# Head-value gating moved from VectorE to ScalarE and GpSimd, with later preparation of the next image

### What does this kernel compute?

```python
gray  = einsum('bchw,c->bhw', x, (0.2989, 0.587, 0.114))
edges = conv(gray, scharr)                        # two 3x3 filters
h     = abs(edges).sum(axis=1) / 2

xn = layernorm(h)
q, k, v = xn @ Wq, xn @ Wk, xn @ Wv               # 16 heads of 64; 4 memory keys and values put ahead
dots = 10 * einsum(l2norm(q), l2norm(k))
dots = einsum('hg,bgij->bhij', W_pre_th, dots)    # heads mixed, causal mask
keep the 64 largest of each row; attn = softmax(dots)
attn = einsum('hg,bgij->bhij', W_post_th, attn)
o = (attn @ v) * head_scale * sigmoid(xn @ Wg + bg)
h = h + o @ Wo
h = h + relu(layernorm(h) @ w1 + b1) @ w2 + b2
```

### Which lines change?

ScalarE copies the four banks of head values as they are to SBUF and GpSimd multiplies them by the gates there. A new GpSimd step, `gate_one`, adds one to all gates ahead of that. Two semaphores are added: TensorE waits for the gated heads before the projection, ScalarE before it overwrites the gates. In the tables the steps move: in middle images gray goes from slot 0 to slot 2, the two edge filters from slots 2 and 3 to 3 and 4, moments and norm1 from slot 4 to 5, gates 1 to 3 later in slots 4 and 5, and v from slots 0, 1 and 2 (units 0; 1 to 3; 4) to 0, 1 and 2 (units 0; 1 and 2; 3 and 4). In the last image the four gatings are no longer spread over slots 0 to 2. For the last two half images, `own_values`, VectorE gates as before, with the wait on the gates raised to that of all images.

```diff
--- before.py
+++ after.py
@@ -43,7 +43,7 @@
     6: (("cur", "softmax"), ("cur", "keep_h"), ("cur", "v", 1, 3)),
     7: (("next", "gray"), ("cur", "softmax"), ("cur", "v", 3, 5)),
     8: (("cur", "softmax"), ("cur", "gate", 0, 1), ("next", "edges", 0, 1), ("cur", "gate", 1, 2), ("next", "edges", 1, 2),
-        ("cur", "gate", 2, 4), ("next", "moments"), ("next", "norm1")),
+        ("cur", "gate", 2, 4), ("next", "moments"), ("next", "norm1"), ("cur", "gate_one")),
     9: (("cur", "softmax"), ("next", "xn_t"), ("next", "q", 0, 2)),
     10: (("cur", "softmax"), ("next", "q", 2, 4), ("next", "k", 0, 1)),
     11: (("next", "sum_q"), ("cur", "softmax"), ("next", "k", 1, 2), ("next", "turn_q"), ("next", "k", 2, 4),
@@ -57,14 +57,14 @@
 }
 
 SCHEDULE = {
-    0: (("prev", "values", 0, 3), ("cur", "softmax"), ("prev", "values", 3, 4), ("prev", "gate_heads", 0, 3),
-        ("prev", "move_h"), ("prev", "gate_heads", 3, 4), ("next", "load_x"), ("cur", "v", 0, 1), ("next", "gray")),
-    1: (("cur", "v", 1, 4), ("cur", "softmax"), ("cur", "keep_h")),
-    2: (("cur", "softmax"), ("cur", "v", 4, 5), ("next", "edges", 0, 1)),
-    3: (("cur", "softmax"), ("next", "edges", 1, 2)),
-    4: (("cur", "gate", 0, 1), ("cur", "softmax"), ("next", "moments"), ("cur", "gate", 1, 2), ("next", "norm1"),
-        ("cur", "gate", 2, 4), ("next", "xn_t")),
-    5: (("cur", "softmax"),),
+    0: (("prev", "values", 0, 3), ("cur", "softmax"), ("prev", "values", 3, 4), ("prev", "gate_heads", 0, 4),
+        ("next", "load_x"), ("cur", "v", 0, 1)),
+    1: (("cur", "softmax"), ("prev", "move_h"), ("cur", "v", 1, 3), ("cur", "keep_h")),
+    2: (("cur", "softmax"), ("cur", "v", 3, 5), ("next", "gray")),
+    3: (("cur", "softmax"), ("next", "edges", 0, 1)),
+    4: (("cur", "gate", 0, 1), ("cur", "softmax"), ("next", "edges", 1, 2), ("cur", "gate", 1, 2)),
+    5: (("cur", "softmax"), ("next", "moments"), ("next", "norm1"), ("cur", "gate", 2, 4), ("next", "xn_t"),
+        ("cur", "gate_one")),
     6: (("prev", "project"), ("cur", "softmax")),
     7: (("cur", "softmax"), ("next", "q", 0, 1)),
     8: (("prev", "add_project"), ("next", "q", 1, 3), ("cur", "softmax"), ("prev", "norm2"), ("next", "q", 3, 4)),
@@ -80,10 +80,10 @@
 }
 
 LAST_SCHEDULE = {
-    0: (("prev", "values", 0, 1), ("prev", "gate_heads", 0, 1), ("prev", "values", 1, 2),
-        ("prev", "gate_heads", 1, 2), ("cur", "softmax"), ("prev", "values", 2, 4), ("cur", "v", 0, 1)),
-    1: (("prev", "gate_heads", 2, 3), ("cur", "softmax")),
-    2: (("cur", "softmax"), ("prev", "move_h"), ("prev", "gate_heads", 3, 4)),
+    0: (("prev", "values", 0, 3), ("cur", "softmax"), ("prev", "values", 3, 4), ("prev", "gate_heads", 0, 4),
+        ("cur", "v", 0, 1)),
+    1: (("cur", "softmax"),),
+    2: (("cur", "softmax"), ("prev", "move_h")),
     3: (("cur", "keep_h"), ("cur", "gate", 0, 1), ("cur", "softmax")),
     4: (("cur", "softmax"), ("cur", "gate", 1, 2), ("cur", "v", 1, 2), ("cur", "gate", 2, 3), ("cur", "v", 2, 4)),
     5: (("cur", "softmax"),),
@@ -330,6 +330,8 @@
         dots_ready = sem("dots_ready")
         mem_v_here = sem("mem_v_here")
         gates_ready = sem("gates_ready")
+        heads_copied = sem("heads_copied")
+        heads_gated = sem("heads_gated")
         xn2_done = sem("xn2_done")
         h_kept = sem("h_kept")
         h_moved = sem("h_moved")
@@ -696,6 +698,16 @@
                     pool.wait_ge(xn2_done, tally(xn2_done))
                     chain(pool.tensor_tensor(h_new[:, lo], h_new[:, lo], b2_sb[:], ALU.add))
                     pool.sem_inc(own_mid_ready, 1)
+                if step == "gate_one":
+
+                    pool.wait_ge(gates_ready, tally(gates_ready))
+                    chain(pool.tensor_scalar(gate_t[:], gate_t[:], 1.0, 1.0, ALU.add, ALU.mult))
+                if step == "gate_heads":
+                    for g in range(lo, hi):
+                        fs = slice(2 * g, 2 * g + 2)
+
+                        pool.wait_ge(heads_copied, tally(heads_copied))
+                        pool.tensor_tensor(heads_t[:, fs, :], heads_t[:, fs, :], gate_t[:, fs, :], ALU.mult).then_inc(heads_gated, 1)
                 if step == "norm2":
                     normalise_prepare(1)
                 if step == "move_h":
@@ -835,11 +847,11 @@
                                 h = 2 * f + e
                                 o = ps[DH * e:DH * e + DH, N * (f % 2) + i0:N * (f % 2) + N]
                                 mm = pe.matmul(o, vals[:, DH * h:DH * h + DH], pt[:, h, :], start=(n == 0), stop=(n == 2))
-                    mm.then_inc(pe_dve[BANK[u]], 1)
+                    mm.then_inc(pe_act[BANK[u]], 1)
 
             def project():
-                for g in range(FT // 2):
-                    copied(f"values.{g}")
+
+                pe.wait_ge(heads_gated, tally(heads_gated, FT // 2))
                 ps = take_bank("project")
                 for t in range(TT):
                     for f in range(FT):
@@ -1338,7 +1350,14 @@
                         act.sem_inc(bank_free[BANK[u]], 1)
                         act.dma_start(v_sb[0:MEM, 0, :].rearrange("m (h d) -> m h d", h=H),
                                       mem_v.rearrange("h m d -> m h d")).then_inc(mem_v_here, 16)
+                if step == "gate_heads":
+                    for g in range(lo, hi):
+                        u = f"values.{g}"
+                        both(act.copy(heads_t[:, 2 * g:2 * g + 2], halves(full(u))), u, heads_copied)
                 if step == "gate":
+                    if lo == 0 and i:
+
+                        act.wait_ge(heads_gated, tally(heads_gated, FT // 2))
                     for n in range(lo, hi):
                         u = f"gate.{n}"
                         ps = full(u)
@@ -1559,18 +1578,6 @@
                     dve.bn_aggr(mv[:, w, t, :], stats[:, t, :]).then_inc(mv_ready, 1)
 
 
-            def gate_heads(lo, hi):
-                for g in range(lo, hi):
-                    u = f"values.{g}"
-                    ps = full(u)
-                    fs = slice(2 * g, 2 * g + 2)
-                    if g == 0:
-
-                        dve.wait_ge(gates_ready, tally(gates_ready))
-                    dve.scalar_tensor_tensor(out=heads_t[:, fs, :], in0=gate_t[:, fs, :], scalar=1.0,
-                                             in1=ps[:].rearrange("p (f n) -> p f n", n=N), op0=ALU.add, op1=ALU.mult
-                                             ).then_inc(bank_free[BANK[u]], 1)
-
             def background(step, i, lo=0, hi=1):
                 own = slice(P * lo, P * lo + P)
                 if step == "mem_norms":
@@ -1612,7 +1619,7 @@
                         fs = slice(FT // 2 * n, FT // 2 * (n + 1))
                         if lo == 0 and n == 0:
 
-                            dve.wait_ge(gates_ready, tally(gates_ready))
+                            dve.wait_ge(gates_ready, tally(gates_ready, B))
                         dve.scalar_tensor_tensor(out=heads_t[:, fs, own], in0=gate_t[:, fs, own], scalar=1.0,
                                                  in1=ps[:].rearrange("p (f n) -> p f n", n=P), op0=ALU.add, op1=ALU.mult
                                                  ).then_inc(bank_free[BANK[u]], 1)
@@ -1645,8 +1652,6 @@
                     dve.wait_ge(dve_step, tally(dve_step))
                     dve.sem_inc(bank_free[BANK[step]], 1)
                     dve.sem_inc(out_ready, 1)
-                if step == "gate_heads":
-                    gate_heads(lo, hi)
                 if step == "add_project":
                     ps = full("project")
```

### Where does the old version spend its time?

One profiled execution on the slowest core, in us unless ns is written; L12 is line 12 of the kernel. 1 busy time (PEld: TensorE's weight loads), 2 busy tenths in 40 slices (PEclk: granted clock), 3 DMA queues, 4 the chain that ended last, 5 costly groups with the idle time before them and its releaser, 6 DMA issues. The chain is left out here.

```text
span 556.3 us, 9981 instructions; the slowest of 8 cores (545.4 to 556.3 us)
## 1 busy us (share of the span) xinstructions
PE 470.9 (85%) x2604; PEld 341.0 (61%) x2604; DVE 444.5 (80%) x2282; ACT 291.8 (52%) x947; POOL 181.4 (33%) x359
## 2 busy tenths in 40 slices
PE   6865878979777999898689998988799697878986
PEld 5644753658554546786567656856686455556866
DVE  3327715989989598989998699999998999899721
ACT  3332684447766146667675266576971565444301
POOL 6352333321735133126711423228420312321000
PEclk9995977989865599899889999999899799688998
DMA  6941013101011301111011311111111102200000
GB/s 205 273 143 21 7 26 93 29 12 22 4 19 24 77 5 28 29 22 19 11 20 23 97 19 22 27 22 22 19 26 36 21 13 32 41 8 0 21 11 11
DMA packets 26441, 21.70 MB, mean 39 GB/s; under 512 B 9540, under 2 KB 25092, under 8 KB 26384
## 3 DMA queue, kind: packets, MB, share of 16 engines
q1 hardware_dynamic: 22280, 15.69, 14.6%
q10 hardware_dynamic: 4104, 5.37, 3.0%
HBM read 10.83 MB, written 1.05 MB: 21 GB/s over the span
## 5 line engine op out<-in xcount | busy, mean ns | idle before, releaser
L1508 DVE MAX8 cut<-work 128x8 f32<-128x132 f32 (+20 forms) x588 | 171.8, 333 | 0.4
L1502 DVE MATCH_REPLACE8 work<-cut,work 128x132 f32<-128x132 f32 (+20 forms) x492 | 159.3, 331 | 0.0
L629 POOL TENSOR_TENSOR scores<-scores,future 128x8 f32<-128x8 f32 x128 | 24.8, 216 | 214.1 <-ACTq L1173 212.7
L805 PE MATMUL pt_ps<-mix_n,probs 128*128 128x128 f32 (+15 forms) x400 | 72.0, 306 | 21.5 <-ACT mix_n L1197 21.4
L805 PEld LDWEIGHTS pt_ps<-mix_n,probs 128*128 128x128 f32 (+15 forms) x400 | 48.5, 167 | 51.3 <-ACT mix_n L1197 33.1
L1197 ACT ACTIVATE mix_n<-post_mix,inv_total 128x128 f32<-128x128 f32 x128 | 44.3, 395 | 47.4 <-DVE inv_total L1534 38.8
L1211 ACT COPY pt<-pt_ps 128x128 f32<-128x128 f32 (+16 forms) x196 | 40.6, 264 | 46.8 <-PE pt_ps L805 44.0
L790 PE MATMUL score_ps<-by_row,pre_mix 128*128 128x232 f32 (+16 forms) x136 | 52.6, 479 | 12.6 <-POOL by_row L642 12.3
L642 POOL TENSOR_TENSOR by_row<-by_row,k_rows 128x512 f32<-128x512 f32 (+13 forms) x64 | 49.7, 776 | 30.3 <-DMA by_row<-dots 30.2
L893 PE MATMUL bank<-k_t,q_t 64*128 64x132 f32 (+1 forms) x256 | 44.0, 426 | 12.5 <-ACT wide L1375 5.7
L1188 ACT ACTIVATE probs<-scores,neg_max 128x132 f32<-128x132 f32 (+27 forms) x128 | 46.3, 397 | 1.4 <-ACT scores L1165 0.3
(11 more groups left out here) (188 smaller groups left out, 818.0 us busy)
## 6 DMA issues: line engine op xcount, KB each, us to landing
x_in<-in_x_dram ACTq DMA_DIRECT2D x3, 768.0 KB, 7.4
w_sb<-in_L_ffn_w_dram SPq DMA_DIRECT2D x2, 1024.0 KB, 15.1
by_row<-dots SPq DMA_DIRECT2D x8, 130.0 KB
wq_sb<-in_L_attn_Wq_dram ACTq DMA_DIRECT2D x1, 1024.0 KB, 12.0
wk_sb<-in_L_attn_Wk_dram ACTq DMA_DIRECT2D x1, 1024.0 KB, 14.1
wv_sb<-in_L_attn_Wv_dram SPq DMA_DIRECT2D x1, 1024.0 KB, 10.5
wo_sb<-in_L_attn_Wo_dram SPq DMA_DIRECT2D x1, 1024.0 KB, 13.6
wg_sb<-in_L_attn_Wg_dram SPq DMA_DIRECT2D x1, 1024.0 KB, 15.4
```

The costliest lines, as they stand in the source:

```text
L805: last_mm = pe.matmul(pt_ps[k][0:j1 - j0, P * t:P * t + P], probs[:, s % 2, k, j0:j1], mix_n[:, s % 2, k, :], start=True, stop=True)
L1502: dve.match_replace(wrk[k], cut8[:, s % 2, k, :], src[k] if r == 1 else wrk[k], TAKEN).then_inc(block_step[k], 1)
L1508: dve.max(cut8[:, s % 2, k, :], wrk[k]).then_inc(block_step[k], 1)
```

### How fast was the old version?

| | |
|---|---|
| median of 3 runs | 557.92 us (557.6 to 562.26) |
| profiled execution | 557.97 us |
| its span, slowest core | 556.3 us (cores 545.4 to 556.3) |
| VectorE busy | 444.5 us (80%) |
| TensorE matmuls busy | 470.9 us (85%) |
| ScalarE busy | 291.8 us (52%) |
| GpSimd busy | 181.4 us (33%) |

### What was expected?

VectorE's top-k searches were taken to set the pace, with TensorE nearly as full. The sum was 558 + 5 (two middle images) - 3 (last image) = 560 us, range 551 to 567.

### Did it help?

The kernel now needs 2.3% more time.

| | before | after |
|---|---|---|
| median time | 557.92 us | 572.51 us |
| ratio, 95% interval | | 1.023 (1.018 to 1.028) |
| profiled execution | 557.97 us | 571.13 us |
| spans of the cores | 545.4 to 556.3 us | 558.2 to 569.4 us |
| VectorE busy, slowest core | 444.5 us | 436.6 us |

A forecast was written before the change was run, and what follows sets the result against it.

The forecast's parts named there:

- a change within 1%: Case for the whole kernel's time: within 1% of the kernel before, chance 0.41; slower by over 1% had 0.33, faster 0.26.
- Gating leaves VectorE: 6.7 us a middle image: Twelve head-value banks' gating off VectorE: 8.2 us of work and 12.0 us of waiting, some 6.7 us for each of three images.
- Most of it isn't kept, 2 to 3 us stay: Middle image: next long search's scores queue on TensorE behind head-value products and v; moving one v unit saves 2 to 3 us.
- Three to four us early at the end of the next long search: Middle image: with 1 us of moments also moved away, VectorE reaches that search's end 3 to 4 us earlier.
- A hole of about 6 us: After the long search now ahead of moments: scores come some 8.5 us later, VectorE is ready after 2.4.
- the terms named, 4.2, 2.5 and 1 us: Chain to the scores: moments to normalised rows 4.2; ScalarE's tanh and xn_t copy about 2.5; probability and score copies about 1.
- GpSimd's addition of one to the gates: On GpSimd ahead of the mask in the hole: four times 0.62 us, or 2.5 us.
- A middle image ends 2 to 3 us later: Net effect of early gain and hole in each middle image: 2 to 3 us later, two images 5 us.
- the 1 us of moments: VectorE's moments work ahead of the long search, moved out of the way: counted toward reaching that search's end earlier.
- The last image keeps 3 us: Last image: about 3 us of its gating gain is kept.
- The rival that the new work on ScalarE and GpSimd slows the searches: Experiments' rival, without a chance: the gating's new work on ScalarE and GpSimd, its copies and products, makes the loss.

### Why was the prediction wrong: the wait was foreseen, its price was not?

The main cause of the measured outcome is the move of moments, norm1, the last gates and the transposes from slot 4 to slot 5 of the middle images, behind a long search. With that move alone in the kernel before, VectorE was idle 6.5 to 6.7 us ahead of the 188-wide search on all eight cores, and on a core at a clock like those before the stretch took 20.1 us instead of 12.1; with the whole new order and the old gating a middle image took 123.4 us instead of 115.8 on such a core; with the order of the preparation put back and the new gating kept, the kernel was as fast as before (ratio 0.997, 0.991 to 1.003). The whole change cost 14.6 us: 572.51 for 557.92 us, ratio 1.023 (1.018 to 1.028). The forecast was a loss of 2 us, with a change within 1% as the likeliest case, so that its sign came out right says little; what it had right is the mechanism.

Point by point, with a stretch running from the start of one long search to the start of the next, a search named by the width of its scores, the hole being VectorE's wait before the 188 search, and times of image 2 unless another is named:

- **Gating leaves VectorE: 6.7 us a middle image.** Right. The stretch with the gating went from 21.1 to 14.2 us in image 2.
- **Most of it isn't kept, 2 to 3 us stay.** Right. The next stretch grew from 11.9 to 15.9 us, with 2.4 us of waiting before the 220 search; 6.9 less 4.0 leaves 2.9.
- **Three to four us early at the end of the next long search.** Right only where TensorE kept its clock: on two cores the three stretches up to that search (gating, v, edges) took 42.2 us for 46.1, or 3.9 less. On four others the third stretch took 15.9 instead of 12.1 us and nothing was left. On all of them TensorE had waited 2.3 us for gray, which now stands only one slot ahead of its use; on the four it then ran the edge products at a granted clock of 0.50 for 8 us, and the scores came 4.1 to 4.2 us late (4.9 us on the slowest core, one of two with 16.6 us). In the middle images of the kernel before no core had this wait, and all ran these products at 1.00. The prediction had no term for the late edges.
- **A hole of about 6 us.** Right: 6.8 and 6.4 us on the slowest core, 6.3 to 6.8 us on all. The scores were to come 8.5 us after the search (the terms named, 4.2, 2.5 and 1 us, give 7.7; the mask was not priced), and came after 8.9 (227.14 to 235.99). The expected cause, the chain from moments by GpSimd, ScalarE and TensorE to the scores, is what the rows show. GpSimd's addition of one to the gates took 1.9 us instead of 2.5 and was over at 234.51, before the scores were copied at 235.34: it was not on the path.
- **A middle image ends 2 to 3 us later.** This is the step that failed: +4.4 us in image 1 and +10.2 us in image 2 at the median core. Three things are in the difference. The first and largest is the low clock in the late edges, which ate the whole lead on six of eight cores in image 2 (3.8 us or more). The second is a slip in the sum: the 1 us of moments was counted as gained ahead of the long search, but not as work that comes back behind it; the forecast's own terms give 6 and 1, less 3 to 4, which is 3 to 4 us an image. The third is that the stretch with the hole cost more than 7 us. It cost 8.4 us on the two cores that kept their clock in the edges: 6.7 of hole, 0.7 of moved work, and 1.0 of longer waiting for ScalarE's exponentials behind the first maximum, whose cause was not followed. It cost 9.5 us on the four, where that last wait grew by 2.0. The rest of the image added 0.5 and 0.9 us. In sum the image took 10.4 us longer on four cores, and 5.0 on the two that kept their clock in the edges (122.8 for 117.8 us on the same two cores).
- **The last image keeps 3 us.** Mis-sized: 0.8. The gating stretch gave 2.8 us (17.0 to 14.2), and the next ones took about 2 back, with a wait of 1.6 us on the slowest core before the 220 search.

The sum of the forecast was +5 - 3 us; the measured terms at the median core are +4.4 + 10.2 - 0.8, and +0.3 before image 1. The rival that the new work on ScalarE and GpSimd slows the searches is out: MAX8 took 333 ns and MATCH_REPLACE8 331 ns in both kernels. The Trainium skill (GPSIMD Engine Reference, Key points) says that GpSimd shares its SBUF interfaces with VectorE, with contention for some instructions; for these searches the trace shows none in their mean durations.

What stays open: the late edges have no price of their own in time, since the run that put only them back ran at a much lower clock (592.51 us). With the old gating they cost nothing in image 1: among cores with the same first stretch it took 122.6 us with the whole new order and 122.8 and 122.9 us with only moments and what follows moved. With the new gating they cost the 3.8 us above, where the clock fell.

### What carries over to other kernels?

Place a serial chain over several engines by the long piece of work that follows it on the bound engine, not by how full its slot is: here 4.2 us of moments to normalised rows were free ahead of a 10 us search and cost 8 us a time behind it. When scores are prepared two slots ahead, look for what stands before them in each engine's order; moving the chain one slot further only moved the wait (6.8 us before one search became 5.3 us before the next, and the kernel took 583.69 us). A gain on the busiest engine is worth no more than the lead of the next thing that it waits for: of 6.9 us, 2.9 were kept. Compare like cores: three cores of the kernel before already had a 2.1 us wait at the end of an image that two cores of the changed one had too, and set against cores without it the change looks 2 us dearer than it is.

### What did the runs show of the hardware?

After 4.5 us without a matmul TensorE's granted clock was 0.50 (1.2 GHz) for the next 4 us on the slowest core, in which four transposes took 1.11 us for 0.60, and two score products 1.68 us for 0.93. On every core and in both middle images of the changed kernel the clock was 0.50 in the second microsecond after this wait. A shorter wait, 2.3 us for gray in image 2, was followed by 8 us at 0.50 on six cores and by 1.00 on the other two. The Trainium skill (TensorE: Matmul & The Clock Gate, HAM oscillation) describes a clock that falls in idle gaps between short bursts of matmuls; the rows agree on the fall behind a gap, though the matmuls ahead of the 4.5 us wait had kept TensorE busy for all of the 4 us from 222 to 226 us.

In the run with gray and edges put back the granted clock of core 0 was 0.81 from 240 to 270 and from 300 to 360 us, with TensorE busy throughout, and 0.77 to 0.82 on the other cores. The Trainium skill (TensorE: Matmul & The Clock Gate, Part 1) gives 13/16 of the clock, which is 0.81, when three cores of a die run dense matmuls. The changed kernel does not fit that alone: its eight cores had TensorE busy for 24.7 to 27.3 us of the 30 from 240 to 270 us, and all were granted 1.00. No run here shows what brings the lower clock.
